# A decoder layer with a selective scan: C products split between two engines, attention inputs resident during the scan, head operands stored in 4 KB rows

## What was changed

- Every fourth C product (units 0, 4, 8, ... of a batch) is made by GpSimd. ScalarE copies C out of PSUM into `cs` first, and GpSimd multiplies after it has made the input of the unit three further on.
- Silu of the gate is written back into PSUM, and the gate product reads it there.
- Means, scales and norms of batches 0 to 2 are made inside the scan, one batch late.
- `wk`, `wq`, `wv` and the context of batch 0 get a place of their own at the arena's end and are loaded before the scan. The position and tail rows of `oper` are written during the scan.
- `oper` has the order side, batch, group, row, head, token, so that one row of a group's operand is 4 heads x 512 tokens x 2 bytes = 4 KB in one piece. The weights' columns are permuted to suit. The products are stored by channel half `c`, K and Q in turn.
- For batch 0, SyncE stores and loads K and ScalarE's queue stores and loads Q of the first half. Both masks of batch 0 are loaded at once and converted by VectorE. The context and mask of batch b+1 are asked for before the last group of batch b.

```diff
-        oper = nc.dram_tensor("oper", (SIDES, H, R_END, T), BF16).ap()
+        oper = nc.dram_tensor("oper", (SIDES, B, G, R_END, HG, L), BF16).ap()
+        pos_wide = nc.dram_tensor("pos_wide", (3, SIDES, B, HG, L), BF16).ap()
...
+        Z_AT = (10, 17, 22, 27)
+        SILU_AT = (13, 19, 24, 30)
+        ASIDE = range(0, UNITS, 4)
+        AFTER = 3
+        MEANS_AT, SCALE_AT, NORM_AT = 13, 17, (18, 19, 21, 22)
+        GATE_AT = (15, 20, 25)
...
+        def c_read(engine, b, u):
+            if u in ASIDE:
+                engine.wait_ge(cs_done, SEED + len(ASIDE) * b + ASIDE.index(u) + 1)
+            else:
+                engine.wait_ge(hc_done, SEED + (UNITS - len(ASIDE)) * b + on_dve(u) + 1)
...
+        def store_side(engine, b, i):
+            side, c = 1 - i % 2, i // 2
+            for p, part in enumerate((Q_PART, K_PART)[side]):
+                engine.dma_start(oper[side, b, 2 * c:2 * c + 2, p * HD:(p + 1) * HD].rearrange("g i j t -> g (i j) t"),
+                                 split[:, side, part, c, :]).then_inc(st_op[b % 2][c], 16)
+        def stored(engine, b, c):
+            engine.wait_ge(st_op[b % 2][c], (b // 2 + 1) * SIDES * PRODUCTS * 16)
+        def load_side(engine, k, side):
+            b, g = divmod(k, G)
+            engine.dma_start(qk[0:R_END, side, g].rearrange("r j t -> r (j t)"),
+                             oper[side, b, g].rearrange("r j t -> r (j t)")).then_inc(ld_qk[g], 16)
...
 # SyncE, ahead of the scan
+            load_ctx(0)
+            load_weights(wk, "wkT", ld_aw)
+            load_weights(wq, "wqT", ld_aw)
+            load_weights(wv, "wvT", ld_aw)
...
 # SyncE, behind the scan
-            for b in range(B):
-                if b:
-                    load_ctx(b)
-                    load_mask(b)
-                    load_mask_t(b)
...
-                sp.wait_ge(st_op[b], SIDES * DC * PRODUCTS * 16)
-                sp.wait_ge(st_tail, 9 * 16)
-                for g in range(G):
+            sp.wait_ge(gate_st, SEED + IC * B)
+            for side, (name, landed) in enumerate((("mask", ld_mq), ("maskT", ld_mk))):
+                sp.dma_start(first_masks[:, side], a[name].rearrange("b (t p) k -> b p t k", p=P)[0]).then_inc(landed, 16)
+            sp.wait_ge(st_tail, (3 + SIDES * PRODUCTS) * 16)
+            store_operands(0, 0)
+            stored(sp, 0, 0)
+            load_side(sp, 0, 1)
+            store_operands(0, 2)
+            load_operands(1)
+            stored(sp, 0, 1)
+            load_operands(2)
+            load_weights(wo, "woT", ld_aw)
+            load_ctx(1)
+            load_mask(1)
+            load_operands(3)
+            for b in range(1, B):
+                load_mask_t(b)
+                for i in range(SIDES * DC):
+                    store_operands(b, i)
+                stored(sp, b, 0)
+                stored(sp, b, 1)
+                for g in range(G - 1):
                     load_operands(G * b + g)
+                if b + 1 < B:
+                    load_ctx(b + 1)
+                    load_mask(b + 1)
+                load_operands(G * b + G - 1)
...
 # TensorE, add_states: waits for the product's maker
-                pe.wait_ge(hc_done, SEED + UNITS * b + u + 1)
+                if u in ASIDE:
+                    pe.wait_ge(hp_done, SEED + len(ASIDE) * b + ASIDE.index(u) + 1)
+                else:
+                    pe.wait_ge(hc_done, SEED + (UNITS - len(ASIDE)) * b + on_dve(u) + 1)
...
 # ScalarE, in the scan
-                    nc.scalar.activation(zs[:, c, :], misc, ACT.Silu).then_inc(zs_done, 1)
+                    nc.scalar.activation(misc, misc, ACT.Silu).then_inc(zs_done, 1)
+                def keep_c(u):
+                    i = ASIDE.index(u)
+                    act.wait_ge(c_mm, SEED + UNITS * b + u + 1)
+                    act.wait_ge(hp_done, SEED + len(ASIDE) * b + i)
+                    nc.scalar.activation(cs, Cp, ACT.Copy).then_inc(cs_done, 1)
...
+                    if u - 2 in ASIDE:
+                        keep_c(u - 2)
...
 # ScalarE, behind the scan
+            act.wait_ge(lo2_done, 2)
+            store_side(act, 0, 1)
+            stored(act, 0, 0)
+            act.wait_ge(st_tail, (3 + SIDES * PRODUCTS) * 16)
+            load_side(act, 0, 0)
+            act.wait_ge(lo2_done, 4)
+            store_side(act, 0, 3)
...
 # GpSimd, in the scan
+                    if u - AFTER in ASIDE:
+                        i = ASIDE.index(u - AFTER)
+                        pool.wait_ge(scan_done, SEED + UNITS * b + u - AFTER + 1)
+                        pool.wait_ge(cs_done, SEED + len(ASIDE) * b + i + 1)
+                        nc.gpsimd.tensor_tensor(hs[:, (u - AFTER) % RH], hs[:, (u - AFTER) % RH], cs, ALU.mult).then_inc(hp_done, 1)
+                    if u == SCALE_AT and not first_batch:
+                        row_scale(b - 1)
...
 # VectorE, in the scan
-                    dve.wait_ge(scan_done, SEED + UNITS * b + u + 1)
-                    dve.wait_ge(c_mm, SEED + UNITS * b + u + 1)
-                    nc.vector.tensor_tensor(hs[:, u % RH], hs[:, u % RH], Cp, ALU.mult).then_inc(hc_done, 1)
+                    if u not in ASIDE:
+                        dve.wait_ge(scan_done, SEED + UNITS * b + u + 1)
+                        dve.wait_ge(c_mm, SEED + UNITS * b + u + 1)
+                        nc.vector.tensor_tensor(hs[:, u % RH], hs[:, u % RH], Cp, ALU.mult).then_inc(hc_done, 1)
...
-                nc.vector.tensor_tensor(zs[:, c, :], zs[:, c, :], gate[:, c % 2, :], ALU.mult).then_inc(gate_done, 1)
+                nc.vector.tensor_tensor(zs[:, c, :], misc, gate[:, c % 2, :], ALU.mult).then_inc(gate_done, 1)
```

More of the change, by code:

```diff
@@ L102, in tail_rows @@
 def tail_rows():
-    rows = np.zeros((SIDES, H, 3 + PRODUCTS, T), np.float32)
+    rows = np.zeros((SIDES, G, 3 + PRODUCTS, HG, L), np.float32)
     for h in range(H):
@@ L107, in tail_rows @@
         for p in range(PRODUCTS):
-            rows[0, h, 3 + p] = slope[Q_PART[p]]
-            rows[1, h, 3 + p] = -slope[K_PART[p]]
-        rows[1, h, 0:3] = 1.0
+            rows[0, h // HG, 3 + p, h % HG] = slope[Q_PART[p]]
+            rows[1, h // HG, 3 + p, h % HG] = -slope[K_PART[p]]
+    rows[1, :, 0:3] = 1.0
     return rows.astype(mybir.dt.np(BF16))
@@ L172, in place @@
                                **{k: s for k, s in zip(names, shape)})
+        TOP_AT = AREN - 3 * DC * D - DC * L
+        at[0] = TOP_AT
+        wk = place([DC, D])
+        wq = place([DC, D])
+        wv = place([DC, D])
+        cT = place([DC, L])
+        rT = cT
+        assert at[0] == AREN
+        at[0] = 0
         in_w = place([DC, 2 * DI])
@@ L247, in decoder_kernel @@
         on = (on0, on1)
+        assert at[0] <= TOP_AT - TT * D
+        at[0] = TOP_AT - TT * D
         res2 = place([TT, D])
-        assert at[0] <= AREN
+        assert at[0] <= TOP_AT
         at[0] = 0
@@ L340, in decoder_kernel @@
             sem(n) for n in ("s2_mm", "ex_done", "av_done", "os_done", "sum_mm", "rinv_done", "inv_mm", "on_done"))
-        st_op = [sem(f"st_op{b}") for b in range(B)]
+        st_op = [[sem(f"st_op{b}_{c}") for c in range(DC)] for b in range(2)]
         ld_qk = [sem(f"ld_qk{g}") for g in range(G)]
-        op2_mm, res2_done, bn2_done, mv2_done, rs2_st, rs2_done, x2_done, x2t_mm, x2t_done = (
-            sem(n) for n in ("op2_mm", "res2_done", "bn2_done", "mv2_done", "rs2_st", "rs2_done", "x2_done",
+        op2_mm, res2_done, x2_done, x2t_mm, x2t_done = (
+            sem(n) for n in ("op2_mm", "res2_done", "x2_done",
                              "x2t_mm", "x2t_done"))
@@ L445, in _ @@
             sp.wait_ge(st_pos, 16)
[L446 to L455, removed]
             for n, part in enumerate(FILL):
@@ L481, in _, with every_batch @@
                 load_b_rows(slice(k, k + 1), k)
+            for j in range(HG):
+                sp.dma_start(pos_wide.rearrange("n s b j t -> (n s) b j t")[:, :, j, :],
+                             pos_rows.rearrange("n s (b t) -> (n s) b t", b=B)).then_inc(st_pos, 16)
+            def every_batch(v):
+                return v.rearrange("(o g) r j t -> o g (r j t)", o=1)
+            sp.dma_start(oper[0, :, :, R_MAX:R_QPOS].rearrange("b g r j t -> b g (r j t)"),
+                         every_batch(a["tails"][0]).broadcast_to([B, G, (3 + PRODUCTS) * HG * L])).then_inc(st_tail, 16)
+            sp.dma_start(oper[1, :, :, R_MAX:R_KPOS].rearrange("b g r j t -> b g (r j t)"),
+                         every_batch(a["tails"][1, :, 0:3]).broadcast_to([B, G, 3 * HG * L])).then_inc(st_tail, 16)
+            sp.dma_start(oper[1, :, :, R_QPOS:R_END].rearrange("b g r j t -> b g (r j t)"),
+                         every_batch(a["tails"][1, :, 3:]).broadcast_to([B, G, PRODUCTS * HG * L])).then_inc(st_tail, 16)
+            sp.wait_ge(st_pos, 16 * (HG + 1))
+            for side, (at, part_of) in enumerate(((R_QPOS, Q_PART), (R_KPOS, K_PART))):
+                for p in range(PRODUCTS):
```

(74 more changed lines are left out.)

142 lines of the change are left out of this document (59 added, 83 removed).

## What the kernel has to compute

```python
# Mamba block (512 inner channels, 16 states)
xi, z = split(x @ in_proj.T);  xc = silu(conv4(xi) + conv_b)
dt, Bm, Cm = split(xc @ x_proj.T);  delta = softplus(dt @ dt_proj.T + dt_b)
h[t] = exp(delta[t] * A) * h[t-1] + delta[t] * Bm[t] * xc[t]      # scan over t
y[t] = sum_n h[t, :, n] * Cm[t, n]
out = ((y + xc * D) * silu(z)) @ out_proj.T
x = layernorm(x + out)
# cross attention, head width 16
Q, K, V = x @ W_q.T, ctx @ W_k.T, ctx @ W_v.T
s = Q K^T / 4 - slope[head] * (query_pos - key_pos);  s = -inf where mask == 0
m = max(s);  e = exp(s - m);  attn = e / (1 + sum(e))
x = layernorm(x + (attn @ V) @ W_o.T)
# experts: router MLP, top 2 of 8, then
x = layernorm(x + x + sum_of_two(weight * expert(x)))
```

## Where the time went without the edit

| what | value |
|---|---|
| median of 3 runs | 1561.08 us (1560.03 to 1563.46) |
| profiled execution | 1559.62 us, span in the trace 1557.8 us |
| TensorE matmul busy | 1158.7 us (74%) |
| VectorE busy | 962.7 us (62%) |
| ScalarE busy | 649.1 us (42%) |
| GpSimd busy | 536.3 us (34%) |
| mean granted TensorE clock | 0.893 |
| scan instruction (line 1397, VectorE) | 128 times, mean 2279 ns |
| TensorE waiting for the context (line 741) | 58.5 us in 3 waits, the longest 23.0 us |
| TensorE waiting for operands (line 774) | 30.4 us in 3 waits, the longest 27.2 us |

### Its profile

How to read it: one execution, slowest core, us unless ns; L and a number is a source line. 1 busy time by engine, 2 the same in 40 slices (tenths; PEclk the granted TensorE clock), 3 DMA queues, 4 the chain that set the end, 5 groups by cost and what they waited for, 6 DMA issues and landing times.

```text
span 1557.8 us, 18547 instructions
## 1 busy us (share of the span) xinstructions
PE 1158.7 (74%) x5634; PEld 639.2 (41%) x5675; DVE 962.7 (62%) x1460; ACT 649.1 (42%) x1145; POOL 536.3 (34%) x292
## 2 busy tenths in 40 slices
PE   6653477877887787534695895999993299999990
PEld 2211122332332332320232342344452299999990
DVE  4887899999999999714463563666513123323225
ACT  3554354354354354110354453456542043444332
POOL 1113876676666665140400400400003421112112
PEclk8886799999999999975798897999996599999995
DMA  5500102002002000042423223221058211111104
GB/s 171 186 1 1 68 1 108 0 14 108 0 13 108 0 13 0 28 163 71 125 78 87 96 68 86 96 69 59 1 198 301 85 34 34 40 34 37 37 24 168
DMA packets 75238, 109.56 MB, mean 70 GB/s; under 512 B 6754, under 2 KB 61666, under 8 KB 72962
## 3 DMA queue, kind: packets, MB, share of 16 engines
q1 hardware_dynamic: 71778, 99.58, 19.3%
q0 software_dynamic: 3408, 9.33, 1.7%
HBM read 79.60 MB, written 31.26 MB: 71 GB/s over the span
## 4 chain that ended last, share of the span: by engine, by line
PE 45%; DVE 17%; issue 11%; DMA 6%; POOL 6%; SPq 4%; DVEq 1%; ACT 0%; POOLq 0%; ACTq 0%
PE bank L960 9%; PE bank L971 9%; DVE arena L1430 7%; DVE arena L1397 5%; PE bank L786 4%; PE bank L799 4%; PE bank L774 3%; SPq L524 3%; DMA arena<-in_ctxT 3%; POOL arena L1225 3%; PE bank L691 3%; PE bank L788 3%; POOL sorted_x L1300 2%; PE bank L741 2%; PE bank L757 2%
## 5 line engine op out<-in xcount | busy, mean ns | idle before, releaser
L1225 POOL TENSOR_TENSOR arena<-arena 128x1024 f32<-128x1024 f32 x128 | 300.2, 2356 | 131.5 <-PE bank L691 129.1
L1491 DVE CUSTOM_DVE_ANT_0 arena<-bank,arena 128x512 bf16<-128x512 f32 x256 | 174.6, 691 | 209.4 <-PE bank L774 206.7
L1397 DVE TENSOR_TENSOR_SCAN arena<-bank,arena 128x1024 f32<-128x1024 f32 x128 | 291.5, 2279 | 4.5 <-POOL arena L1225 4.5
L1068 ACT ACTIVATE bank<-arena 128x511 f32 x256 | 166.2, 681 | 233.9 <-DVE arena L1397 233.7
L691 PE MATMUL bank<-arena,cst 128*128 128x512 f32 x512 | 259.4, 632 | 0.6
L1107 ACT ACTIVATE arena<-bank 128x512 f32<-128x512 f32 x256 | 152.2, 598 | 208.2 <-PE bank L788 176.8
L670 PE MATMUL bank<-arena,onehot 96*128 (+1 forms) x256 | 80.5, 397 | 136.9 <-DVE arena L1430 132.1
L1169 ACT ACTIVATE arena<-bank,arena 128x128 f32<-128x128 f32 x312 | 89.0, 369 | 178.5 <-PE bank L960 178.5
L1430 DVE TENSOR_TENSOR arena<-arena,bank 128x1024 f32<-128x1024 f32 x128 | 153.1, 1196 | 8.6 <-PE bank L670 8.6
L960 PE MATMUL bank<-arena 128*128 128x128 f32 x1248 | 147.2, 276 | 0.2 <-DVE arena L1666 0.2
L960 PEld LDWEIGHTS bank<-arena 128*128 128x128 f32 x1248 | 143.9, 193 | 0.6 <-DVE arena L1666 0.6
(11 more groups left out here) (175 smaller groups left out, 1454.0 us busy)
## 6 DMA issues: line engine op xcount, KB each, us to landing
arena<-b_rows SPq DMA_DIRECT2D x16, 1024.0 KB, 4.7
arena<-in_we SPq DMA_DIRECT2D x16, 1024.0 KB, 13.1
arena<-oper SPq DMA_DIRECT2D x32, 444.0 KB
oper<-arena SPq DMA_DIRECT2D x96, 128.0 KB
arena<-sorted_x SPq DMA_DIRECT2D x39, 128.5 KB
arena<-in_mask SPq DMA_DIRECT2D x4, 1024.0 KB, 11.7
arena<-in_maskT SPq DMA_DIRECT2D x4, 1024.0 KB, 5.2
arena<-results SPq DMA_DIRECT2D x8, 512.0 KB, 8.5
```

The lines of the kernel that those rows point to most:

```text
L1068: last = nc.scalar.activation(dA[:, u % RA, j, 1:], delta[:, c, tok(b, L - 1, 1)], ACT.Exp, scale=A_neg[:, c, n:n + 1])
L1225: nc.gpsimd.tensor_tensor(hs[:, u % RH], dx[:, c % 2:c % 2 + 1, :].broadcast_to([P, QN, L]), Ball[:, q * QN:(q + 1) * QN, :], ALU.mult).th ...
L1397: nc.vector.tensor_tensor_scan(h, banks[:, u % RA * QN * L:(u % RA + 1) * QN * L], h, 0.0, ALU.mult, ALU.add).then_inc(scan_done, 1)
L1491: nc.vector.tensor_tensor_reduce(junk[:, m % 2, :], bank[m % 2][:, :], mq[:, k // G % 2, t, :], -1.0, 3e38, ALU.add, ALU.min, negm[:, k % ...
```

## Timing with the edit

The edit cost 5.0% of the run time.

The changed kernel takes 1638.89 us (median of 4 runs, 1636.42 to 1641.13) against 1560.66 us: 1.0497 times as long, 95% interval 1.0477 to 1.0517, where 1430 us was forecast. The profiled execution has a span of 1634.5 us against 1557.8 us.

The account below looks back on a forecast made before the run. VectorE was taken to set the scan's pace, narrowly ahead of GpSimd, with late transfers idling TensorE afterwards. The sum was 1561 - 27 - 68 - 36 = 1430 us, range 1400 to 1465.

Parts of the forecast that it names:

- 27 us off the scan: Scan stage, 163 to 640 us: 32 C products moved to GpSimd take 38 us off VectorE; with some stalls, 27 us off.
- 68 us off the stretch between scan and attention: 640 to 765 us: first attention step about 42 us after the scan's last unit instead of 114; 72 us off, 68 counted.
- 36 us off the batches behind: Later attention batches: TensorE idles 22 and 20 us; cheaper issues and context ahead of the last group remove most, 36 us.
- 4 KB rows were to cut a load's issue to about a quarter: Operand loads before attention: eight issues cost 6 us each on SyncE; 4 KB rows should cut each to about a quarter.
- The two queues were meant to share the work of the first group: Between scan and attention: two queues store and load the first group, part of the 72 us off, 68 counted.
- some stalls: Scan: TensorE adds states in order and waits for GpSimd's late product; of 38 us leaving VectorE, 27 us off was taken.
- Norms into the scan, cheaper gates: Scan: first three batches' norms move in, 12 x about 0.6 us; the gate product, reading PSUM, gets cheaper.
- The way to a slower kernel that the forecast named: Scan: GpSimd's port shared with VectorE holds up every unit 1.1 us, 140 us in all; about 1570 us; slower 0.03.

## Afterwards

### Why the forecast was wrong

The forecast was 1430 us, 131 us less than before, and the kernel took 1638.89 us, 78 us more. Its sum had three terms: 27 us off the scan, 68 us off the stretch between scan and attention, 36 us off the batches behind. Each is judged here, and first the one that it did not have.

**The main cause: operand stores on 2 DMA engines in place of 8.** The forecast had no term for the stores (0.57 us an issue before) and looked at the 4 KB rows of the loads alone. Leaving them without a price is the step that turned a gain into a loss: the new order of the DRAM tensor made the slowest dimension of a store's DRAM side 2 groups, where it had been 8 heads. Stores then moved 49 GB/s on 2.2 engines' time instead of 191 GB/s on 8.7, with the same 1 KB packets at the same 22 GB/s per engine; an issue held SyncE for 2.6 us in the median, and ScalarE, which stored beside it, for 5.1 us. The number of stores per batch stayed 24, but TensorE waited 110.5 us for operands instead of 30.4. With each store cut into its two groups, so that 64 rows come first, the kernel took 1487.1 us: that is 152 us less, more than the whole gap of 78 us to the kernel before. The cut gives a store 16 engines; with 8, as before the change, nothing was run.

The Trainium skill, DMA: Bandwidth & Descriptors, section "Why a DMA increments its semaphore by 16 and not by 1", has a rule for this: the number of engines is the largest up to 16 that divides the slowest dimension (other than 1) of both sides. By that rule 8 heads give 8 engines, 2 groups 2, 64 rows 16, and the traces agree with 8, 2 and 16 small packets a store; the engines' time of 8.7 and 2.2 is near 8 and 2.

**4 KB rows were to cut a load's issue to about a quarter: the issues got cheaper, the loads hardly faster.** The duration of a load's issue, before and after:

```profile
L524 SPq DMA_DIRECT2D arena<-oper x32: 235/2986/6615, 694.6 to 1067.1; - x32
```

```profile
L463 SPq DMA_DIRECT2D arena<-oper x31: 233/345/7624, 680.6 to 1144.4; - x31
```

The median fell from 2.99 to 0.35 us, and the blocked issues became fewer: added up, SyncE spent 103 us in them before and 41 us after. But the longest, 6.0 to 6.6 us before, still took 5.2 to 7.6 us. The step that failed is that fewer rows to describe would bring the operands sooner. Loads of 111 rows moved 71 GB/s on 3.2 engines' time in 1 KB packets before (704 to 730 us) and 79 GB/s on 3.0 in 4 KB packets after: what bounded them was the engines, since 111 has no divisor up to 16 but 3 and 1. With the stores cut and the loads cut into 96 and 15 rows as well, no load's issue on SyncE took more than 0.60 us and the kernel took 1459.26 us, 27.8 us less again.

```profile
704.00:730.00 26.00, 16.16 (x42) 3.66 (x43) 16.89 (x53) 2.91 (x5) 0.00 (x0) 0.53 0.20 71
```

This is that stretch of the kernel before; the last two columns are the DMA share and GB/s.

**68 us off between scan and attention, 36 us in the batches behind: neither came, as the transfers beneath the plan were slow.** Measured: 27.9 and 51.7 us added. The two queues were meant to share the work of the first group. Both put their stores on the same 2 engines, so each issue took about twice as long, and ScalarE, in its queue's stores and waits until 713.7 us, kept TensorE's transposes waiting 56.2 us for a copy out of PSUM:

```profile
PE bank L824 <- DMA arena<-oper: 110.5, 4, 37.7
PE bank L780 <- ACT arena L1140: 56.2, 1, 56.2
```

With the stores and the loads both cut, the last tile came 96.6 us earlier than before the change, near the 104 us of the two terms. Their split was not as forecast: the first step stood 62.7 us behind the last unit instead of 94.2 (31.5 us off, not 68), and from there to the last tile it took 348.5 us instead of 415.6 (67.1 us off, not 36). Part of this is a mark that the forecast misread. It put the first step before at 114 us behind the last unit; it was 94 us behind it, and TensorE was then held up inside that step by the next context until 752.5 us. Taken from the end of that hold-up, the terms are 55 and 43 us. That the sum still came near is in part luck, as two errors in size cancel.

**27 us off the scan: 2.6 us were measured, which is within the spread of that mark.** It starts its last unit at 631.7 to 636.5 us in three profiles of the same scan program, against 634.5 us before. The work did leave VectorE: it was busy for 434.1 us in 163 to 637 us, against 464.1 us before, and both had by then all but ended the scan. The step that failed is that "some stalls" would leave 27 us of this. VectorE's waits in 200 to 600 us rose from 7.8 to 32.6 us. The largest waits around them (us in total, times, longest):

```profile
POOL arena L1309 <- ACT arena L1119: 61.4, 22, 5.7
...
PE bank L745 <- POOL arena L1309: 48.0, 26, 3.8
...
DVE arena L1523 <- PE bank L721: 21.8, 17, 4.4
```

GpSimd's product (line 1309) waits for ScalarE's copy of C, TensorE's addition (line 745) for that product, and VectorE's product (line 1523) for TensorE's spread of C (line 721).

The forecast named TensorE's addition in unit order as what might stall, and TensorE did wait 48.0 us for GpSimd's product there. But with that addition moved behind two others these waits vanished and the scan got 18 us longer, so the order alone is not what cost the 27 us. With ScalarE's copy of C left out, the additions in unit order and as many operations on GpSimd (which multiplied by another tile, so C was missing from every fourth product), the scan's last unit came 26.2 us earlier and the kernel took 1611.75 us. With the copy kept and every eighth product on GpSimd, the last unit came 12.5 us earlier than with none there, and the kernel took 1627.34 us. So the loss hangs on the way of C from TensorE through ScalarE to GpSimd: C has one tile in PSUM, and the next spread waits for the copy. Leaving the copy out took away three things at once, GpSimd's wait for the copy, the next spread's wait for it, and 1.02 us of ScalarE's time for each copy. Which weighs most stays open, and so does whether another place for the copy in ScalarE's order would help.

**Norms into the scan, cheaper gates: they cancel, and a norm's price was too low.** With all C products back on VectorE the changed kernel's last unit starts at 634.4 us, the kernel before's at 634.5. A gate product with one operand in PSUM takes 686 ns in the median instead of 1480 with both in SBUF. The norms of 128 by 256 were priced at about 0.6 us; they took 0.41 us in the median behind the scan before, and 1.32 us on average inside it (10 of the 12), beside a busy GpSimd. First the kernel before, then the changed one (its last line from the groups of 200 to 600 us: busy us, mean ns, idle us):

```profile
L1421 DVE TENSOR_TENSOR arena<-arena x16: 679/1480/2455, 225.0 to 642.8; 128x512 f32<-128x512 f32 x16
L1457 DVE TENSOR_SCALAR xx<-xx,meanvar,rstd x16: 396/408/3805, 647.0 to 662.6; 128x256 f32<-128x256 f32 x16
```

```profile
L1513 DVE TENSOR_TENSOR arena<-bank,arena x16: 662/686/692, 222.4 to 640.2; 128x512 f32<-128x512 f32 x16
L1500 DVE TENSOR_SCALAR xx<-xx,mv,rs x10 | 13.2, 1316 | 0.0
```

The Trainium skill, GPSIMD Engine Reference, section "Specifications", has GpSimd and VectorE share SBUF interfaces, with contention for VectorE instructions that have two SBUF inputs or a 2-port mode. The trace agrees: before the change the two gate products beside an idle GpSimd took 679 and 691 ns, the slowest 2455, and the C products, with an operand in PSUM, stayed at 1.20 us (1196 and 1202 ns) under a GpSimd that went from 319 to 392 us busy. The way to a slower kernel that the forecast named, a port that holds up every unit, did not happen: the scan instruction took 2280 ns on average, 2279 before.

### What to carry to other kernels

When a DRAM tensor is reordered, read the slowest dimension of both sides of every transfer that touches it, stores and loads alike: few packets do not help a transfer that runs on 2 or 3 engines. The DMA share of a stretch with one kind of transfer and a full queue, times 16, comes near the number of engines at work, and a DMA issue that lasts as long as its bytes at that rate is a full queue, not the cost of an issue. And work moved to an idle engine is worth what is left after its operands' way there: count the engines that C passes, and what waits for each.

### What the runs showed of the hardware

- In full queues a DMA engine moved about 22 GB/s in 1 KB packets (191 GB/s over 8.7 engines' time, 49 over 2.2, 71 over 3.2) and 26 GB/s in 4 KB packets (79 over 3.0). A quarter of the packets brought 18% here, the number of engines up to four times. Cut to 64 KB on 16 engines the stores moved 87 GB/s over 5.7 engines' time, 15 GB/s each.
- The packets under 512 B came to 8 a store with 8 heads outermost in DRAM, 2 with 2 groups, 16 with 64 rows, and 3 a load of 111 rows (12 for 4 loads in 704 to 730 us before).
- A blocked issue holds the whole engine: ScalarE computed nothing from 651.2 to 713.8 us, and its twelve stores' issues took 54 us of that.
- Two queues whose transfers need the same few engines gain nothing: 48 GB/s together in 710 to 716 us, 49 GB/s from SyncE's queue alone in 795 to 830 us.
- A VectorE operation from SBUF to SBUF stretched beside GpSimd: the gate product of 128 by 512 from 0.68 to as much as 2.46 us, the norm of 128 by 256 from 0.41 to as much as 2.19 us inside the scan. The same gate product with an operand in PSUM stayed at 0.66 to 0.69 us.
